# Layer norms of attention and of the second routing on ScalarE, in pairs over four steps, their bias from GpSimd

### Which function is being tuned?

```python
def _layernorm(x, axis=-1, eps=1e-05):
    m = jnp.mean(x, axis=axis, keepdims=True)
    v = jnp.var(x, axis=axis, keepdims=True)
    return (x - m) / jnp.sqrt(v + eps)

x = x + 0.5 * ffn(_layernorm(x))    # 8 experts, top 2, capacity 512
x = x + attention(_layernorm(x))    # 16 heads of 16
x = x + 0.5 * ffn(_layernorm(x))
```

### What does the change do?

`norm_dve` is no longer called for attention (`ln["att"]`) and the second routing (`ln["r1"]`); the first routing keeps it. GpSimd works out SHIFT = -mean * rstd behind rstd (two more operations on 128x8), and ScalarE applies x * rstd + SHIFT, tiles 2i and 2i+1 in step 12 + i (attention) or 24 + i (second routing), behind the exponentials of that step. The token numbers in column D of `XN` are still written by VectorE. Ahead of the loop and behind it ScalarE applies all eight tiles before its first turn copy.

```diff
+        def shift_pool(pool, s, b):
+
+            nc.gpsimd.tensor_scalar(MNEG[:, :], MV[:, 0:TPB, 0], -1.0, None, ALU.mult).then_inc(s["rstd_link"], 1)
+            pool.wait_ge(s["rstd_link"], 2 + 2 * b)
+            pool.wait_ge(s["rstd"], 2 * b + 1)
+            nc.gpsimd.tensor_tensor(SHIFT[:, :], MNEG[:, :], RSTD[:, 0:TPB], ALU.mult).then_inc(s["rstd"], 1)
+
+        def norm_act(act, s, b, i):
+
+            act.wait_ge(s["rstd"], 2 * b + 2)
+            for t in (2 * i, 2 * i + 1):
+                nc.scalar.activation(XN[:, t, 0:D], xb(b, t), ACT.Identity, bias=SHIFT[:, t:t + 1],
+                                     scale=RSTD[:, t:t + 1]).then_inc(s["xn"], 1)
+
-        def norm_pool(pool, s, b, m=0):
+        def norm_pool(pool, s, b, m=0, shift=False):
...
+            if shift:
+                shift_pool(pool, s, b)
...  side_dve
-            if pre and step == 12:
-                if prev:
-                    dve.wait_ge(rt[1]["sent"], b)
-                norm_dve(dve, ln["att"], b + 1)
...
             if prev and step == 24:
-                norm_dve(dve, ln["r1"], b - 1, XN, True)
+                dve.wait_ge(rt[1]["sent"], b)
+                nc.vector.tensor_copy(XN[:, :, D], KC[:, bass.ds(K_ROW + (b - 1) * TPB, TPB)])
...  groups_act, behind the exponentials of the step
+                if pre and step in range(12, 16):
+                    if prev and step == 12:
+                        act.wait_ge(rt[1]["sent"], b)
+                    norm_act(act, ln["att"], b + 1, step - 12)
+                if prev and step in range(24, 28):
+                    norm_act(act, ln["r1"], b - 1, step - 24)
...  ScalarE, ahead of attention
             ffn_act(act, 0)
+            for i in range(4):
+                norm_act(act, ln["att"], 0, i)
...  ScalarE, behind the last batch
             for what, i in sum(END, []):
+                if (what, i) == ("turn_route", 0):
+                    act.wait_ge(rt[1]["sent"], NB)
+                    for n in range(4):
+                        norm_act(act, ln["r1"], NB - 1, n)
```

More of the change, by code:

```diff
@@ L157, in build @@
         RSTD = sb("RSTD", [P, NB * TPB], F32)
+        MNEG = sb("MNEG", [P, TPB], F32)
+        SHIFT = sb("SHIFT", [P, TPB], F32)
         LA = sb("LA", [P, TPB, NE], F32)
@@ L288, in norm_pool @@
             nc.gpsimd.tensor_scalar(VE[:, :], MV[:, tiles, 1], EPS, None, ALU.add).then_inc(s["rstd_link"], 1)
-            pool.wait_ge(s["rstd_link"], 1 + b)
+            pool.wait_ge(s["rstd_link"], 2 * b + 1 if shift else 1 + b)
             nc.gpsimd.tensor_tensor(RSTD[:, tiles], VE[:, :], NEGHALF[:, :], ALU.pow).then_inc(s["rstd"], 1)
+            if shift:
+                shift_pool(pool, s, b)
         def turn_pe(s, src, i, bk):
@@ L1193, in groups_pool @@
                 if pre and step == 12:
-                    norm_pool(pool, ln["att"], b + 1)
+                    norm_pool(pool, ln["att"], b + 1, shift=True)
                 if pre and step == 14:
@@ L1197, in groups_pool @@
                 if prev and step == 22:
-                    norm_pool(pool, ln["r1"], b - 1)
+                    norm_pool(pool, ln["r1"], b - 1, shift=True)
                 if prev and step == 46:
@@ L1425, in _ @@
             stats_dve(dve, ln["att"], 0)
-            norm_dve(dve, ln["att"], 0)
             dve.wait_ge(at["const"], 4)
@@ L1449, in _ @@
             dve.wait_ge(rt[1]["sent"], NB)
-            norm_dve(dve, ln["r1"], NB - 1, XN, True)
+            nc.vector.tensor_copy(XN[:, :, D], KC[:, bass.ds(K_ROW + (NB - 1) * TPB, TPB)])
             for what, i in turns2 + logit + rank:
@@ L1500, in _ @@
             pool.wait_ge(at["const"], 4)
-            norm_pool(pool, ln["att"], 0)
+            norm_pool(pool, ln["att"], 0, shift=True)
             for n in range(len(BEGIN) + 1):
@@ L1510, in _ @@
             batches(groups_pool, pool)
-            norm_pool(pool, ln["r1"], NB - 1)
+            norm_pool(pool, ln["r1"], NB - 1, shift=True)
             route_pool(pool, rt[1], NB - 1)
```

### What does the profiler show before the change?

The page is one execution under the profiler, slowest core; times in us unless marked ns, Lnnn a source line. Parts: engine busy times, 40 slices in busy tenths (PEclk is TensorE's granted clock), DMA queues, the critical chain, the costliest instruction groups (busy, mean ns, idle before and its releaser), DMA issues. The chain is left out here.

```text
span 1797.8 us, 31566 instructions
## 1 busy us (share of the span) xinstructions
PE 1501.5 (84%) x10048; PEld 1078.6 (60%) x10048; DVE 1118.6 (62%) x2599; ACT 774.8 (43%) x1634; POOL 652.6 (36%) x621
## 2 busy tenths in 40 slices
PE   2347999999964789989998998999964999999991
PEld 1336888888963235435544554453443889988881
DVE  5553445454536888879987998778544454555555
ACT  1112444444412165665564556556632444444430
POOL 1573445555533303401341234030033444444541
PEclk9999999999986689999998999999985999999996
DMA  9824222222021311222122312121014222222226
GB/s 326 285 94 132 88 93 92 93 93 89 27 84 60 116 59 55 86 66 84 55 77 71 91 51 80 58 86 50 2 47 152 65 80 76 91 90 93 93 78 232
DMA packets 127899, 168.19 MB, mean 94 GB/s; under 512 B 15557, under 2 KB 112399, under 8 KB 126720
## 3 DMA queue, kind: packets, MB, share of 16 engines
q1 hardware_dynamic: 111344, 130.52, 23.1%
q0 software_dynamic: 12288, 32.14, 5.1%
q10 hardware_dynamic: 4160, 4.19, 0.7%
HBM read 100.70 MB, written 67.60 MB: 94 GB/s over the span
## 5 line engine op out<-in xcount | busy, mean ns | idle before, releaser
L969 ACT ACTIVATE PR<-bank 128x512 f32<-128x512 f32 (+3 forms) x768 | 350.0, 491 | 221.8 <-PE bank L959 170.8
L909 DVE TENSOR_REDUCE MX<-bank 128x1 f32<-128x512 f32 (+3 forms) x608 | 365.6, 654 | 71.3 <-PE bank L898 44.7
L565 DVE CAST HH<-GE 128x512 fp32r<-128x512 f32 x256 | 138.3, 540 | 350.6 <-ACT GE L528 349.8
L497 PE MATMUL bank<-W2H,HH 128*128 128x256 f32 x1024 | 288.0, 281 | 10.9 <-DVE HL L567 10.8
L528 ACT ACTIVATE GE<-bank 128x512 f32<-128x512 f32 x256 | 151.8, 598 | 325.9 <-PE bank L484 311.5
L497 PE MATMUL bank<-W2H,HL 128*128 128x256 f32 x1024 | 285.7, 279 | 0.0
L497 PE MATMUL bank<-W2L,HH 128*128 128x256 f32 x1024 | 285.7, 279 | 0.0
L956 PE MATMUL bank<-STQ,STK 99*128 99x512 bf16 (+3 forms) x768 | 250.3, 338 | 21.1 <-ACT PR L969 12.9
L894 PE MATMUL bank<-STK,STQ 96*128 96x512 bf16 (+3 forms) x768 | 237.8, 347 | 20.4 <-DVE MX L909 15.1
L642 POOL DMA_INDIRECT token_out<-YS,GOAL x128 | 129.1, 1009 | 346.1 <-ACT YS L542 313.3
L497 PEld LDWEIGHTS bank<-W2H,HH 128*128 128x128 f32 x1024 | 192.2, 188 | 25.3 <-issue 12.8
(11 more groups left out here) (140 smaller groups left out, 2299.3 us busy)
## 6 DMA issues: line engine op xcount, KB each, us to landing
WRAW<-in_L_ffn_w_dram SPq DMA_DIRECT2D x32, 1024.0 KB, 8.3
XR<-expert_rows SPq DMA_DIRECT2D x32, 514.0 KB, 4.5
qk_parts<-PT SPq DMA_DIRECT2D x32, 384.0 KB, 2.7
STQ<-qk_parts SPq DMA_DIRECT2D x192, 64.0 KB, 2.2
STK<-qk_parts SPq DMA_DIRECT2D x192, 64.0 KB, 2.2
expert_rows<-G SPq DMA_DIRECT2D x16, 514.0 KB, 9.2
token_out<-G SPq DMA_DIRECT2D x8, 1024.0 KB, 14.7
G<-token_out SPq DMA_DIRECT2D x8, 1024.0 KB, 5.5
```

The costliest lines, as they stand in the source:

```text
L497: ins = nc.tensor.matmul(o, h[:, f % 4, rows], w[:, f, :], start=(f == 0 and t % 2 == 0 and i == 0), stop=(f == NF - 1 and i == 2), skip_g ...
L565: nc.vector.tensor_copy(HH[:, f % 4, :], GE[:, f % 2, :]).then_inc(s["h_hi"], 1)
L909: nc.vector.tensor_reduce(rows, o, AX.X, ALU.max).then_inc(at["mx_red"], 1)
L969: nc.scalar.activation(PR[:, n % (2 * GH), 0:cols], STB[n % 2][:, 0:cols], ACT.Exp, scale=SCORE_SCALE).then_inc(at["exp"], 1)
```

### How fast was the old version?

| | before |
|---|---|
| median of three runs | 1802.43 us (1799.41 to 1803.57) |
| profiled execution | 1799.65 us, its span 1797.8 us |
| TensorE matmul busy | 1501.5 us (84%) |
| VectorE busy | 1118.6 us (62%) |
| ScalarE busy | 774.8 us (43%) |
| GpSimd busy | 652.6 us (36%) |
| mean granted TensorE clock | 0.941 |

### What happened to the run time?

The kernel needs nearly the same time, 0.38% more.

The change made the kernel slower: 1807.72 us, median of nine runs (1804.19 to 1811.95), against 1802.43 us before on the same chip (nine runs, 1797.32 to 1809.64). The medians differ by 5.3 us; the ratio estimated from all the runs is 1.0038, 95% interval 1.0023 to 1.0054, some 4 to 10 us.

A forecast was written before the change was run, and what follows sets the result against it. It took TensorE, nearly full in attention, as the bound, the norms costing its time lost beside them. 1802.4 - 8 + 4.5 + 2.5 = 1801.4 us, said as 1800.5 for VectorE's shorter queue elsewhere; range 1794 to 1808 us.

The forecast's parts named there:

- the price of that wait: Attention, step 12: ScalarE waits 2.8 us for the bias and TensorE, out of score banks, some 2.3 us.
- Attention's norms: Attention stage, three batches: moving the norms to ScalarE was to lose a net 1.5 us each, 4.5 us in all.
- VectorE's burst: Attention before the change: the eight norms run together on VectorE, said to cost TensorE 0.76 us.
- The norms on ScalarE: Second routing: tiles in pairs over four steps, below 0.53 us each, mostly into ScalarE's idle time.
- The second routing: Two middle batches: TensorE's 2.46 us wait for VectorE and a lowered clock behind it go, some 4 us back each, 8 us.
- The exposed ends: Ends of the stage, nothing overlapping: first turn copy after all eight norms and bias, over a microsecond more, twice, 2.5 us.
- the strongest way to slower: Bias wait lowers TensorE's clock in three batches, second routing gives back only its pause: 1807 us; slower overall had chance 0.24.
- the three terms: Second routing 8 us back, attention 4.5 us lost, ends of the stage 2.5 us lost.

### Why was the prediction wrong?

The kernel took 1807.72 us against 1802.43 us, by all the runs 0.38% above before (0.23% to 0.54%); 1800.5 us was forecast, with no change that counts the likeliest and the measured time just inside the range's upper end. The main cause: ScalarE, which empties TensorE's two score banks in order, waits at the end of step 12 for attention's bias. With only that wait put in or left out (the pairs on a constant in both, attention's normalisation of three batches left out in both) the kernel took 1808.0 and 1794.3 us on one chip: 13.7 us, more than the whole loss. The step that failed is the price of that wait.

- *Attention's norms were forecast to lose 1.5 us a batch, 4.5 in all, as 2.3 us of pause less 0.76 us that VectorE's burst had cost.* The mechanism was right: ScalarE was forecast to wait 2.8 us and waited 2.83 in that batch, TensorE was forecast to stand 2.3 us and stood 2.52. But the pause is not the cost, and neither size in the subtraction held. The wait cost 3.9 to 5.5 us a batch (by the traces of the two kernels that differ in the wait alone), not 2.3. Two things that the sum left out are in it: ScalarE's wait in the first batch was 4.7 us, and TensorE comes out of the pause at a lowered clock, 0.51, 0.65 and 0.50 over the step behind it in the three batches, where it is 1.00 without the wait. Their shares were not separated. And the burst cost more than the one visible wait of 0.76 us: without the wait, moving it to ScalarE gains 1.9 to 2.7 us. Net 8.6 us were lost for the 4.5 forecast.
- *The norms on ScalarE were put below 0.53 us a tile, a third of a row of three exponentials "of twice the columns" in 1.58 us.* That row joins one exponential of 512 columns and two of 384, so it is no bound for 256. A norm tile takes 0.59 us and a pair 1.09; without the wait ScalarE has room for them.
- *The second routing was to give back 4 us in each of two middle batches.* TensorE's wait of 2.46 us for VectorE did go, but in the trace the change gave back only 0.5 and 2.3 us: TensorE arrived sooner at a stack whose loads SyncE issues behind a store, waited 2.04 and 1.44 us for them, in the first of the two batches with the lowered clock behind it. With the loads issued ahead of that store the trace shows 3.8 and 3.7 us, so the 4 us were there; what failed here is that the gain was ended at VectorE, without asking what TensorE meets next. In the time of that kernel, 1807.04 us and 0.35% above before, the gain could not be seen.
- *The exposed ends were to cost 2.5 us together.* They cost 2.6 and 2.2 us, about twice that, as ScalarE takes 4.04 us for the eight tiles, where VectorE took 2.67, and its turn copies come behind all eight.
- *Named as the strongest way to slower, at 1807 us: the wait for the bias lowers the clock in each batch, and the second routing gives back no more than its pause.* That is what came: the clock fell in each batch, and 0.5 and 2.3 us came back of a pause of 2.5. It was taken out of the sum and left among the 0.24 for a slower kernel.

By the traces the three terms make +8.6 - 2.5 + 4.8 = 10.9 us for the -1.0 forecast; the profiled spans differ by 9.5 us, the medians by 5.3 and the runs as a whole by 4 to 10. Not every time follows the traces: with attention's norms back on VectorE the steps of the norms were as before, but the kernel took 1805.34 us, 0.16% above before (-0.02% to 0.35%), which by itself does not show whether attention's norms are the cause.

What the wait costs depends on what else holds the steps there. Put into the kernel before, with VectorE's burst in place, it cost 1.3, 0.0 and 0.0 us by the trace, as the burst ran inside the pause, and the clock fell in the first batch alone. The runs of that kernel stood 0.38% and 0.28% above before all the same, and neither of two profiled executions shows where; this is left open.

### What carries over to other kernels?

When work moves to an engine that runs its program in order, ask first when its inputs are ready against the place it gets in that program, and what stands behind it there: the norms fitted into ScalarE's idle time, but three waits, 10.4 us in all, ahead of the exponentials cost more than the move was worth (13.7 us between the kernels with and without them). Price a burst by what its removal frees, and then look for the next thing the freed engine will run into, here a load queued behind a store. To weigh a wait, run two kernels that differ in the wait alone, on one chip.

### What did the runs show of the hardware that was not expected?

An ACTIVATE of 128x256 from on-chip memory, with scale and bias read from tiles, takes longer than an exponential of the same size out of a bank with a constant scale. Groups of instructions of the kernel after, shapes apart (after the bar: busy us, mean ns of one):

```profile
L987 ACT ACTIVATE PR<-bank 128x256 f32<-128x256 f32 x128 | 45.0, 383 | 55.6 <-PE bank L977 54.5
...
L298 ACT ACTIVATE XN<-X,SHIFT,RSTD 128x256 f32 x32 | 17.4, 593 | 5.7 <-POOL SHIFT L292 5.7
```

593 ns against 383. The Trainium skill, ScalarE: Activation LUTs, section "What ACT_TABLE_LOAD costs", gives 186 ns plus 0.833 ns a column, and about 93 ns more for each operand of scale or bias that is read from a tile; by that page the norm would be an estimated 585 ns, and the trace agrees.

One program, the constant without the wait, stood at 1.0011 (0.9993 to 1.0029) of before on one chip and at 0.9969 (0.9952 to 0.9985) on another. The intervals do not meet, so ratios taken on two chips, here or elsewhere in this document, are not compared to better than some 0.4%.
